# One exponential of 1536 columns and one of 512 in place of four of 512, in an attention and feed-forward kernel

### Which function is being tuned?

```python
def _L0_attn_ref(x, w_qkv, w_o):             # x: (1, 2048, 256), 16 heads of 128
    B, S, H_DIM = (2, 256, 256)
    N_HEADS, D_HEAD = (16, 128)
    b, s, _ = x.shape
    qkv = jnp.einsum('bsh,hf->bsf', x, w_qkv).reshape(b, s, 3, N_HEADS, D_HEAD)
    q, k, v = (qkv[:, :, 0], qkv[:, :, 1], qkv[:, :, 2])
    q, k, v = (q.transpose(0, 2, 1, 3), k.transpose(0, 2, 1, 3), v.transpose(0, 2, 1, 3))
    scores = jnp.einsum('bhqd,bhkd->bhqk', q, k) / jnp.sqrt(jnp.float32(D_HEAD))
    probs = jax.nn.softmax(scores, axis=-1)
    values = jnp.einsum('bhqk,bhkd->bhkd', probs, v)
    values = values.transpose(0, 2, 1, 3).reshape(b, s, N_HEADS * D_HEAD)
    return jnp.einsum('bsf,fh->bsh', values, w_o)

# _L0_ffn_ref: w1, w2 made ternary (round(w / mean|w|), clipped), gelu(x w1 + b1) w2 + b2
x = x + _layernorm(_L0_attn_ref(_layernorm(x), w_qkv, w_o))
x = x + _layernorm(_L0_ffn_ref(_layernorm(x), w1, b1, w2, b2))
```

### What was edited?

Banks 1, 2 and 3 of a unit are exponentiated by one instruction, which reads three neighbouring banks and writes 1536 columns; bank 0 keeps its own. `rowsum` has two parts in place of four. The semaphore `exp_done` counts two a unit in place of four, and every wait on it is recounted.

```diff
+    EXPS = 2
-        rowsum = sb("rowsum", [P, 2, BANKS])
+        rowsum = sb("rowsum", [P, 2, 2])
 # TensorE, scores(h, par, r, bank)
-                need(pe, exp_done, BANKS * (n - 1) + bank)
+                need(pe, exp_done, EXPS * (n - 1) + (1 if bank else 0))
 # TensorE, turn_columns(h)
-                pe.wait_ge(exp_done, BANKS * min(UNITS * (h + 1) + 3, UNITS * HEADS) if isinstance(h, int)
-                           else BANKS * UNITS * (h + 1) + 3 * BANKS)
+                pe.wait_ge(exp_done, EXPS * min(UNITS * (h + 1) + 3, UNITS * HEADS) if isinstance(h, int)
+                           else EXPS * UNITS * (h + 1) + 3 * EXPS)
 # ScalarE
             def exp_unit(n, r):
                 act.wait_ge(max_ready, n + 1)
-                for b in (1, 2, 3, 0):
-                    act.activation(probs[:, r % 2, b * BANK:(b + 1) * BANK], ps_s[:, score_bank(r, b), :], ACT.Exp,
-                                   bias=negmax[:, r % 2:r % 2 + 1], scale=1.0,
-                                   accum_out=rowsum[:, r % 2, b:b + 1]).then_inc(exp_done, 1)
+                act.activation(probs[:, r % 2, BANK:TOKENS], ps_s[:, 1:BANKS, :].rearrange("p b n -> p (b n)"), ACT.Exp,
+                               bias=negmax[:, r % 2:r % 2 + 1], scale=1.0,
+                               accum_out=rowsum[:, r % 2, 1:2]).then_inc(exp_done, 1)
+                act.activation(probs[:, r % 2, 0:BANK], ps_s[:, score_bank(r, 0), :], ACT.Exp,
+                               bias=negmax[:, r % 2:r % 2 + 1], scale=1.0,
+                               accum_out=rowsum[:, r % 2, 0:1]).then_inc(exp_done, 1)
 # VectorE, row_sum(n, u)
-                dve.wait_ge(exp_done, BANKS * (n + 1))
+                dve.wait_ge(exp_done, EXPS * (n + 1))
```

### Where does the old version spend its time?

How to read it: one execution, slowest core, us unless ns; L and a number is a source line. 1 busy time by engine, 2 the same in 40 slices (tenths; PEclk the granted TensorE clock), 3 DMA queues, 4 the chain that set the end, 5 groups by cost and what they waited for, 6 DMA issues and landing times.

```text
span 1441.6 us, 23518 instructions
## 1 busy us (share of the span) xinstructions
PE 1384.1 (96%) x7282; PEld 1016.5 (71%) x7282; DVE 1193.5 (83%) x2661; ACT 983.5 (68%) x2336; POOL 689.0 (48%) x354
## 2 busy tenths in 40 slices
PE   5999999999999999999999999999999999997998
PEld 4667777676767677776777677776777777665988
DVE  7988888887888888887888788887888888777863
ACT  3787867776777777685768677685768777553442
POOL 4363526263544535262544535262544548891543
PEclk9999999999999999999999999999999999998999
DMA  2100000000000000000000000000000000010001
GB/s 99 59 8 8 8 4 12 1 15 3 8 9 8 10 8 8 1 15 3 8 9 9 10 8 8 1 15 3 8 8 9 1 23 8 20 47 15 23 16 37
DMA packets 16052, 20.81 MB, mean 14 GB/s; under 512 B 1440, under 2 KB 11808, under 8 KB 15904
## 3 DMA queue, kind: packets, MB, share of 16 engines
q1 hardware_dynamic: 15904, 19.01, 4.2%
HBM read 16.91 MB, written 2.10 MB: 13 GB/s over the span
## 4 chain that ended last, share of the span: by engine, by line
PE 89%; DVE 6%; ACT 2%; issue 2%; POOL 1%; DMA 1%; SPq 0%; POOLq 0%; ACTq 0%; DVEq 0%
PE ps_s L468 53%; PE ps_x L468 24%; PE ps_c L525 10%; DVE qmax L926 2%; ACT probs L738 2%; PE ps_c L533 1%; PE ps_s L558 1%; DVE stats L837 1%; DMA acc<-in_x 1%; DVE tmp L849 0%; POOL rstd L306 0%; ACT weighted L750 0%; POOL hid_lo L443 0%; DVE probs L849 0%; PE ps_s L492 0%
## 5 line engine op out<-in xcount | busy, mean ns | idle before, releaser
L738 ACT ACTIVATE probs<-ps_s,negmax 128x512 f32<-128x512 f32 x1024 | 689.9, 686 | 349.4 <-DVE negmax L930 339.8
L926 DVE TENSOR_REDUCE qmax<-ps_s 128x1 f32<-128x512 f32 x1024 | 693.1, 689 | 154.9 <-PE ps_s L468 151.0
L392 POOL TENSOR_TENSOR weighted_sum<-weighted,weighted_sum 128x2048 f32<-128x2048 f32 x90 | 414.7, 4608 | 405.7 <-ACT weighted L750 383.2
L468 PE MATMUL ps_s<-k_hi,q_hi 128*128 128x512 f32 x1024 | 422.5, 413 | 14.6 <-ACT probs L738 14.4
L468 PE MATMUL ps_s<-k_hi,q_lo 128*128 128x512 f32 x1024 | 404.4, 395 | 0.0
L468 PE MATMUL ps_s<-k_lo,q_hi 128*128 128x512 f32 x1024 | 403.0, 394 | 0.0
L468 PEld LDWEIGHTS ps_s<-k_hi,q_hi 128*128 128x128 f32 x1024 | 193.5, 189 | 202.3 <-ACT probs L738 90.0
L468 PEld LDWEIGHTS ps_s<-k_hi,q_lo 128*128 128x128 f32 x1024 | 194.0, 189 | 44.5
L468 PEld LDWEIGHTS ps_s<-k_lo,q_hi 128*128 128x128 f32 x1024 | 194.6, 190 | 27.9
L738 ACT ACTIVATION_READ_ACCUMULATOR probs<-ps_s,negmax 128x1 f32 x1024 | 207.4, 203 | 0.0
L525 PE MATMUL ps_c<-probs,rinv 128*1 128x512 f32 x1208 | 156.9, 591 | 5.8 <-DVE rinv L938 5.8
(11 more groups left out here) (124 smaller groups left out, 1792.8 us busy)
## 6 DMA issues: line engine op xcount, KB each, us to landing
wqk_raw<-in_w_qk SPq DMA_DIRECT2D x16, 256.0 KB, 2.6
ffn_raw<-in_w SPq DMA_DIRECT2D x16, 256.0 KB, 3.1
acc<-in_x SPq DMA_DIRECT2D x4, 512.0 KB, 6.1
wv_raw<-in_w_v SPq DMA_DIRECT2D x16, 128.0 KB, 2.0
wo_raw<-in_w_o SPq DMA_DIRECT2D x16, 128.0 KB, 2.0
x_stage<-in_x SPq DMA_DIRECT2D x4, 512.0 KB, 4.5
out<-acc SPq DMA_DIRECT2D x8, 256.0 KB, 2.1
b<-in_b SPq DMA_DIRECT2D x1, 128.0 KB, 6.8
```

The costliest lines, as they stand in the source:

```text
L392: pool.tensor_tensor(weighted_sum[:, :], weighted[:, :], weighted_sum[:, :], ALU.add).then_inc(weighted_added, 1)
L468: ins = pe.matmul(ps, a, b, start=first and i == 0, stop=last and i == n - 1)
L738: act.activation(probs[:, r % 2, b * BANK:(b + 1) * BANK], ps_s[:, score_bank(r, b), :], ACT.Exp, bias=negmax[:, r % 2:r % 2 + 1], scale=1 ...
L926: dve.tensor_reduce(qmax[:, r % 2, bank:bank + 1], ps_s[:, score_bank(r, bank), :], AX_X, ALU.max).then_inc(qmax_done, 1)
```

### What were the times without the change?

| what | value |
|---|---|
| time, median of 3 runs | 1439.34 us (1438.25 to 1442.63) |
| span of the profiled execution | 1441.6 us |
| TensorE matmul busy | 1384.1 us (96%) |
| VectorE busy | 1193.5 us (83%) |
| ScalarE busy | 983.5 us (68%) |
| GpSimd busy | 689.0 us (48%) |
| chain that ended last, by engine | TensorE 89%, VectorE 6%, ScalarE 2% |
| mean granted TensorE clock | 0.989 |
| starts of five units' first exponentials | 701.53, 706.22, 711.02, 716.05 and 720.41 us |

### What happened to the run time?

Change in run time: +5.5%.

The changed kernel takes 1519.29 us (median of 4, 1516.28 to 1521.53) against 1439.57 us before (median of 4): 79.7 us more, a ratio of 1.0552 (95% interval 1.0533 to 1.0571). The profiled execution has a span of 1514.5 us at a mean granted TensorE clock of 0.998. Inside it, from the first row maximum to the last of the 256 units, are 1343.5 us, against 1268.3 us in the profiled execution before; what lies before and behind the units takes 171.0 us, against 173.2 us.

The account below looks back on a forecast made before the run. The prediction took TensorE as the bound, on 89% of the chain that ended last, and asked whether it is made to wait. Adding 96 us over 64 periods and 5 us for the first head gave 1540 us, range 1510 to 1562 us.

Parts of the forecast that it names:

- ScalarE's saving: ScalarE's exponentials: one of 1536 columns for three saves about 0.45 us a unit, 115 us of ScalarE, none on the path.
- The way to a faster kernel: VectorE's backlog and ScalarE's copies set the pace; exponentials ending earlier let sums and copies go sooner: 1425 us, faster 0.04.
- The loop of a period: Bank release, three banks of scores, way back through the maximum: four units take 20.4 us against 18.88 us.
- Carrying one period to all 64: Over all units: 1.5 us more a period in 64 periods, 96 us.
- the first head: First head: fewer other TensorE products to hide the wait, perhaps 5 us more.

### Why was the prediction right, and where its sum was off?

**The cause.** The main cause of the 79.7 us is that PSUM banks 1, 2 and 3, which have one place each, are held until the 1536-column exponential has ended. TensorE starts bank 1 of the next unit (128 queries of a head against all keys) 1.68 us after the exponential begins instead of 0.93 us, and the wait is longer than what it can do meanwhile in three units of four. Three runs show it. With the four short exponentials kept and the three banks merely held until the third had ended, the kernel took 1630.49 us. With bank 1 exponentiated alone and banks 2 and 3 together it took 1471.83 us. With the wide instruction and all its waits kept but only 171 columns read of each bank, so that it lasted 690 ns and left out two thirds of those exponentials, it took 1430.17 us. The kernel before took 1439.77 us beside them.

**ScalarE's saving is off the path: right.** The forecast was about 0.45 us a unit, 115 us in all, with no effect on the end. ScalarE's busy time fell by 123.4 us (983.5 to 860.1) and its idle time ahead of the exponentials grew by 194.8 us. The way to a faster kernel that the forecast named, earlier sums and copies because ScalarE ends sooner, did not show either: with the wide instruction cut to 690 ns, ScalarE was busy for 643.3 us only, and the 256 units, apart from the returns of the loop over heads, took 1244.0 us in its trace against 1245.1 us before. The wide instruction was put at 1.55 us from the price of 512 more columns in other copies (435 ns); it took 1.543 us.

**The loop of a period: right.** A period is four units in turn, with different products of TensorE between them. The forecast read the next unit's start from a loop: the release of the banks, the scores of three banks, and the way back through VectorE's maximum (1.80 + 2.05 + 1.3 us, which is 5.15 us and was written as 5.2). It had units of 5.2, 5.03, 5.2 and 4.95 us in place of 4.80, 5.03, 4.36 and 4.69 us, 20.4 us in place of 18.88 us. The trace after has 5.18, 5.09, 5.19 and 4.97 us, together 20.43 us. Two of the loop's parts were each off and cancelled, which was luck: bank 1 starts 1.68 us after the exponential and not 1.80 us, because the 0.93 us of before was partly TensorE's own work on the bank ahead and not all the wait for ScalarE; and the scores of three banks take 2.18 us and not 2.05 us, mostly since the first matmul after the stand is followed by the second only after 0.34 us instead of 0.23 us (740.56 to 740.90 us).

**Merging against splitting.** The Trainium skill (Perfetto Trace Analysis, Optimizing Scalar/DVE Operations) says that grouping into larger operations can help "if the engine is saturated", and that where ScalarE is not saturated but causes bubbles elsewhere, breaking instructions up may let work complete sooner. This case agrees as far as it goes: ScalarE was 68% busy, and merging its instructions cost 5.5%; with the wide one broken up into bank 1 alone and banks 2 and 3 together the kernel took 1471.83 us instead of 1519.29 us. No run here has a saturated ScalarE.

**Carrying one period to all 64: the term that was mis-sized.** The forecast multiplied what one period loses by the 64 periods. The predicted 1540 us lies 21 us above the measured 1519.29 us. The sum was 101 us: 1.5 us for each of 64 periods, and 5 us more for the first head. Between the first and the last row maximum the two traces differ by 75.2 us:

| part | forecast | in the traces |
|---|---|---|
| first head | 6 + 5 = 11 us | 11.8 us (69.9 to 81.7 us) |
| 15 other heads | 15 x 6 = 90 us | 15 x 5.5 = 82 us |
| five returns of the loop of two heads | nothing | -18.6 us |

The period that was read happened to be the shortest of a head, 18.88 us. The first period of a head takes 21.29 us before and grows by only 1.2 us, since TensorE has more products there; the second takes 19.16 us and grows by 1.3 us. The larger part was never in the sum. Where the loop over pairs of heads returns, the kernel before lost 23.2 us in all above its usual units, and the changed kernel only 4.6 us. At its third return the kernel before shows TensorE standing and then slow:

```profile
658.43 0.29 PEld L468 LDWEIGHTS ps_s<-k_hi,q_hi 128*128 128x128 f32 x1 [3.94 <-issue]
658.46 0.77 PE L468 MATMUL ps_s<-k_hi,q_hi 128*128 128x512 f32 x1 [3.03 <-ACT probs L738]
659.03 0.63 PE L468 MATMUL ps_s<-k_lo,q_hi 128*128 128x512 f32 x1
659.45 0.63 PE L468 MATMUL ps_s<-k_hi,q_lo 128*128 128x512 f32 x1
```

The stretches from 657 to 667 us before and from 699 to 709 us after, around that return (stretch: us, busy us and instructions of TensorE, its weight loads, VectorE, ScalarE and GpSimd, granted clock, DMA share, GB/s):

```profile
657.00:667.00 10.00, 8.54 (x32) 6.41 (x36) 4.90 (x11) 2.83 (x10) 2.40 (x1) 0.66 0.02 4
```

```profile
699.00:709.00 10.00, 9.11 (x55) 4.88 (x54) 6.83 (x16) 3.77 (x6) 4.28 (x1) 1.00 0.01 2
```

```profile
704.68 0.39 PE L469 MATMUL ps_x<-wo_hi,v_hi 128*128 128x256 f32 x1 [0.55 <-DVE acc L955]
```

Before, most matmuls after the stand of 3.03 us start 0.43 us apart, not 0.23 us, and the granted clock over the stretch is 0.66. After, TensorE goes on without such a stand, waits 0.55 us for VectorE later, and the clock stays at 1.00. The profile puts the 3.03 us down to ScalarE, but the exponentials that these scores need (of the unit before the last) had ended by 653.3 us, and the weight load of the same product (658.43) stood 3.94 us for nothing that the profile shows. What moved in that time is a queue of instructions. The DMA queues of the page before and of the page after (packets, MB, share) have

```profile
q8 instruction: 71, 1.16, 0.3%
```

```profile
q8 instruction: 26, 0.43, 0.1%
```

In the kernel before, q8 moves packets all along, and at each of the five returns one of them starts about 3 us before TensorE goes on (at 655.7 us for the return above). In the changed kernel it moves none between 332 and 1204 us, which covers all five returns. So the returns were dear where instructions were moved anew, and the changed kernel was spared that.

### What carries over to other kernels?

Before merging instructions over several buffers, ask who waits for the first of those buffers: the merged instruction releases all of them at its end, and the saving on a reader that mostly waits is worth nothing. The price is read from one unit: the new release time plus the work still to do after it plus the way back to the reader is a loop, and each unit costs the longer of that loop and the busiest engine's own work. Read more than one period before multiplying, the loop returns too; here they held a fifth of the forecast loss.

### What did the runs show of the hardware?

- The loop over two heads costs at its return, and how much differs between kernels with the same matmuls. Summed over the two units around each of five returns, above the usual, it was 23.2 us before, 4.6 us after, 14.4 us with the banks held until the third exponential, 15.9 us with bank 1 alone and 12.0 us with the short wide instruction. In the kernel before TensorE stood 2.7 to 3.2 us at each return, and in four of the five it then ran for a while at half the clock (1.2 instead of 2.4 GHz): the granted clock of a stretch of 8 to 10 us around the return was 0.79, 1.00, 0.66, 0.83 and 0.66. The short wide instruction's 1430.17 us fits this: its trace was 11.2 us shorter at the returns than that of before, and its median was 9.6 us below.
- The Trainium skill, Runtime: NRT & Kernel Launch, Instruction fetch mechanics, says that a taken branch to a target outside the fetched pages forces a fetch before execution goes on. The traces agree in part. Of the 25 returns in the five traces, 13 have packets of the instruction queue q8 within 5 us before TensorE goes on: five before, two with the banks held, five with bank 1 alone, one (the first) with the short wide instruction. At these 13 TensorE stood 2.5 to 4.4 us and the return cost 2.5 to 6.2 us. At the other 12, q8 moved nothing, no stand was longer than 1.4 us and the return cost 0.7 to 1.7 us, though the branch was taken there too. That q8 is TensorE's own queue is inferred from this; what decides whether the loop is fetched anew was not tried and stays open.
- A merged exponential costs ScalarE 0.679 us for 512 columns, 1.107 us for 1024 in two banks and 1.543 us for 1536 in three, so 0.43 to 0.44 us for each bank more. Each instruction saved with its read of the sum gave back 0.24 us (2.67 us for the four, 708.89 less 706.22; 2.19 us for the two, 741.07 less 738.88; the difference over two).
- After a wait for ScalarE the second matmul of a bank starts 0.34 us after the first (740.56 to 740.90 us), against 0.23 us in an unbroken run. The same 0.34 us stands behind the sums over queries without any wait (744.51 to 744.85 us), so the wait is not its only cause.
